# A vision tower on one core: the expert matrices read as one contiguous run per partition

## The chip, the core and the metric

The kernel runs on one core of one Trainium2 chip. The metric is the device time of one execution in microseconds (us). The core has TensorE (PE, with its weight loads shown apart as PEld), VectorE (DVE), ScalarE (ACT), GpSimd (POOL) and SyncE (SP), which here issues nearly all DMAs. On-chip memory (SBUF) has 128 partitions.

## The reference, cut to what matters

Two images of 256 patches, with a class token each, give 514 tokens of 192 features. They pass attention 0 (12 heads, top-k masked), a mixture of 16 experts with two of them per token, attention 1, and a soft mixture of 64 slots. All is in float32. The change touches the mixture of experts:

```
def step(y, params):
    W1e, b1e, W2e, b2e, ge = params
    h = gelu(jnp.einsum('bld,df->blf', x, W1e) + b1e, approximate=False)
    out = jnp.einsum('blf,fd->bld', h, W2e) + b2e
    return (y + ge[..., None] * out, None)
```

For each expert W1 is 192 x 768, b1 has 768 values and W2 is 768 x 192.

## The kernel before, in words

**Stages.** Attention 0 takes the time up to about 310 us. Then come the router (to 336 us), the experts (to about 490 us), attention 1 (to about 650 us) and the slot mixture, which streams 64 pairs of matrices from memory and ends at 859 us.

**Experts.** Every token is written to two rows of a table in memory, `expert_rows`, sorted by expert and padded so that each block of 128 rows ("tile") has one expert. There are always MT = 23 tiles. For tile j, SP reads the expert's number from `eid` and issues four DMAs into slot j % 4: W1 to `w1e` (96 partitions, L452), W2 to `w2e` (128 partitions, L453), b1 to `b1c` (L454) and the tokens to `xg` (L458, `tokens`). The slots live in buffers that the trace names v and L (W1), w2e and neg (W2) and OT (tokens). Before it loads slot j % 4 anew, SP waits for the output of tile j to be ready and stores it (L463). The four DMAs of a tile raise one semaphore.

**TensorE's order** is written out by hand. For tile j it runs `fc1` of tile j + 1, then `turn_tokens` of tile j + 2 (two transposes, L808 in the trace), then `fc2` of tile j. `fc1` is 12 matmuls: for each of 6 blocks m of 128 hidden units, and each of 2 halves k of the features, the piece of `w1e` is the stationary operand (96 partitions x 128 columns) and 128 token columns stream. Each float32 matmul is two weight loads and two MATMULs in the trace, so `fc1` is x24, recorded at L568. `fc2` is 6 matmuls, x12, with the hidden units stationary and `w2e` (192 columns) streaming. ScalarE applies gelu with the bias column `b1c[:, n, m]` between them.

**Layout of the operands.** In `w1e` partition p holds features p and 96 + p; a block m is columns m*128 to m*128 + 127, which lie side by side. In `w2e` partition p holds hidden units p, 128 + p, and so on, six rows of 192 values (768 bytes) from six places in memory. The bias arrives with the host's layout `b1e[e, p, m]`.

**Other stationary operands** are slices too. Nearly all are contiguous. Two are not: `turn_class` in attention 0 loads `Ls[...][:, :, NP]`, 12 columns (one per head) that stand 257 values, 1028 bytes, apart (the trace shows 128x12, out of cst and L or arena); and the slot stage loads `xr[:, 2*b+q, j:D:3]`, 64 columns 12 bytes apart (128x64, OT).

Of the kernel before, what the change touches and what calls it, by code (L numbers as in the profile page):

```python
# [13 lines left out]
F32 = mybir.dt.float32  # L14
# [6 lines left out]
ds = bass.ds  # L21

P = 128
# [4 lines left out]
D = 192  # L28
KP = 96
KD = D // KP  # L30
# [9 lines left out]
E, FF = 16, 768  # L40
MF = FF // P
# [39 lines left out]
def rows(t):  # L81
    return P if t < TILES - 1 else B


def cols(t):

    if t == TILES - 1:
        return slice(NP, B * NT, NT)
    a = (t // 2) * NT + (t % 2) * P
    return slice(a, a + P)  # L90


def vit_tower(nc, a):
    out = a["out"]
    xs = nc.dram_tensor("expert_rows", (MT * P, D), F32).ap()
    ys = nc.dram_tensor("expert_out", (MT * P, D), F32).ap()
    with ExitStack() as ctx:
        def sb(name, shape, dt=F32):
            return ctx.enter_context(nc.sbuf_tensor(name, shape, dt))

        def sem(name):
            return ctx.enter_context(nc.semaphore(name))
# [5 lines left out]
        def const(name, p=P):  # L108
            lo, hi = CST[name]
            return cst[0:p, lo:hi]  # L110

        ident = const("ident")
# [17 lines left out]
        def take(p, *shape):  # L130
# [6 lines left out]
            if len(shape) == 1:  # L137
# [73 lines left out]
        w1e = [flat(buf)[0:KP, n * KD * FF:(n + 1) * KD * FF].rearrange("p (k f) -> p k f", k=KD)  # L211
               for buf in (v0, L) for n in range(2)]
        w2a = [sb(f"w2e{n}", [P, MF, D]) for n in range(2)]
        w2e = [w2a[0][:, :, :], w2a[1][:, :, :]] + [
            flat(neg)[:, n * MF * D:(n + 1) * MF * D].rearrange("p (m d) -> p m d", m=MF) for n in range(2)]
        yt = [flat(neg)[:, 2 * MF * D + n * D:2 * MF * D + (n + 1) * D] for n in range(NB)]
        hT = [flat(OT0)[:, n * MF * P:(n + 1) * MF * P].rearrange("p (m n) -> p m n", m=MF) for n in range(2)]
        xg = [flat(OT0)[:, 2 * MF * P + n * D:2 * MF * P + (n + 1) * D] for n in range(NB)]
        xgT = [flat(OT0)[0:KP, 2 * MF * P + NB * D + n * KD * P:2 * MF * P + NB * D + (n + 1) * KD * P].rearrange(
            "p (k n) -> p k n", k=KD) for n in range(2)]  # L220
        b1c = sb("b1c", [P, NB, MF])
# [107 lines left out]
        bank = ctx.enter_context(nc.psum_tensor("bank", [P, 8, 512], F32))  # L329
# [33 lines left out]
        s_mw = sem("router_weights_landed")  # L363
# [9 lines left out]
        s_ew = [sem(f"expert_tile_landed_{n}") for n in range(NB)]  # L373
# [37 lines left out]
        def _(sp):  # L411
# [13 lines left out]
            for b in range(B):  # L425
# [2 lines left out]
                sp.dma_start(eyeh[r, :], a["cst"][0:H, at:at + H]).then_inc(s_wo0, 16)  # L428
            sp.dma_start(xs.rearrange("(t p) d -> p t d", p=P),
                         hb[:, 0, :].unsqueeze(1).to_broadcast([P, MT, D])).then_inc(s_xz, 16)  # L430
            sp.wait_ge(s_qps, QT)
            sp.wait_ge(s_vps, 5)
            sp.wait_ge(s_kps, 2 * C0)
# [8 lines left out]
            for n in range(RING):  # L442
                sp.dma_start(arena[:, n * SLOT:(n + 1) * SLOT], f1[n].rearrange("s p f -> (s p) f")).then_inc(s_slot[n // 4], 16)

            w1d = a["w1e"].rearrange("e (k p) f -> e p k f", p=KP)
            w2d = a["w2e"].rearrange("e (c p) d -> e p c d", p=P)
            xsd, ysd = xs.rearrange("(t p) d -> t p d", p=P), ys.rearrange("(t p) d -> t p d", p=P)

            def weights(j, n):
                e = sp.value_load(eid[0:1, j:j + 1] if isinstance(j, int) else eid[0:1, ds(j, 1)],  # L450
                                  min_val=0, max_val=E - 1)
                sp.dma_start(w1e[n], w1d[ds(e, 1)].rearrange("e p k f -> p (e k) f")).then_inc(s_ew[n], 16)  # L452
                sp.dma_start(w2e[n], w2d[ds(e, 1)].rearrange("e p c d -> p (e c) d")).then_inc(s_ew[n], 16)  # L453
                sp.dma_start(b1c[:, n, :], a["b1e"][ds(e, 1)].rearrange("e p m -> p (e m)")).then_inc(s_ew[n], 16)  # L454

            def tokens(j, n):
                src = xsd[j] if isinstance(j, int) else xsd[ds(j, 1)].rearrange("t p d -> p (t d)")
# [2 lines left out]
            def store(j, n):  # L460
                sp.wait_ge(s_ye, j + 3)
                dst = ysd[j] if isinstance(j, int) else ysd[ds(j, 1)].rearrange("t p d -> p (t d)")
                sp.dma_start(dst, yt[n]).then_inc(s_yst[n], 16)  # L463

            sp.wait_ge(s_eid, 1)
            for n in range(2):
                weights(n, n)
# [3 lines left out]
            for n in range(2, NB):  # L471
                weights(n, n)
# [93 lines left out]
        def _(pe):  # L566
            def mm(o, l, r, start=True, stop=True, **kw):
                return nc.tensor.matmul(o, l, r, start=start, stop=stop, **kw)  # L568
# [13 lines left out]
            for t in range(4):  # L582
                b, q = t // 2, t % 2
                for k in range(KD):
                    i = mm(bank[:, t, 0:D], xqb[:, k, t * P:(t + 1) * P], wqb[:, k, :], k == 0, k == KD - 1)
# [183 lines left out]
            for t in range(TILES):  # L769
                if t == TILES - 1:  # L770
                    pe.wait_ge(s_otc, 1)
                for c in range(C0):
                    i = mm(bank[0:rows(t), t, 0:D], OT0[:, c, cols(t)], wo0[:, c, :], c == 0, c == C0 - 1)
# [1 line left out]

            transpose_tiles(1)
            pe.wait_ge(s_xt, 2 * TILES)
            pe.wait_ge(s_mw, 32)
            for t in range(TILES):
                for k in range(KD):  # L780
                    i = mm(bank[0:rows(t), 5, t * E:(t + 1) * E], xT[:, k, cols(t)], wr[:, k, :], k == 0, k == KD - 1)
# [7 lines left out]
            for q in range(TILES):  # L789
                i = mm(bank[:, 5, TILES * E:(TILES + 1) * E], const("ones", rows(q)), ohs[0:rows(q), q, :], q == 0,  # L790
                       q == TILES - 1)
            i.then_inc(s_rkps, 1)
            pe.wait_ge(s_gate, 1)
            for t in range(TILES):
                i = nc.tensor.transpose(bank[0:E, 6 + t // 4, (t % 4) * P:(t % 4) * P + rows(t)], gate[0:rows(t), t, :],
                                        ident[0:rows(t), 0:rows(t)])
            i.then_inc(s_gtps, 1)
            pe.wait_ge(s_gt, 1)
            for t in range(TILES):
                i = mm(bank[0:rows(t), t, 0:D], gT[:, t, 0:rows(t)], b2e[:, :])  # L800
# [4 lines left out]
            def turn_tokens(n, turn):  # L805
                pe.wait_ge(s_ew[n], 64 * turn)
                for k in range(KD):
                    i = nc.tensor.transpose(bank[0:KP, 4 + n % 2, k * P:(k + 1) * P], xg[n][:, k * KP:(k + 1) * KP], ident)  # L808
                i.then_inc(s_gxps, 1)

            def fc1(j, n):
                pe.wait_ge(s_gx, j + 1)
                for m in range(MF):
                    for k in range(KD):
                        i = mm(bank[:, 2 * (n % 2) + m // 3, (m % 3) * P:(m % 3 + 1) * P], w1e[n][:, k, m * P:(m + 1) * P],
                               xgT[n % 2][:, k, :], k == 0, k == KD - 1)
                    if m % 3 == 2:
                        i.then_inc(s_h1ps, 1)
# [26 lines left out]
            for c in range(KD):  # L845
                for b in range(B):
                    for k in range(KD):
                        i = mm(bank[0:KP, 2 * c + b, 0:NT], wq1[:, k, D + c * KP:D + (c + 1) * KP],
                               xT[:, k, b * NT:(b + 1) * NT], k == 0, k == KD - 1)
                i.then_inc(s1_kps, 1)  # L850
            for v in range(6):
# [4 lines left out]
                for k in range(KD):  # L856
                    i = mm(bank[:, 4 + v % 2, 0:D], xT[:, k, cols(v)] if v < 4 else xc1[:, k, v - 4, :],
                           wq1[:, k, 2 * D:3 * D], k == 0, k == KD - 1)
                i.then_inc(s1_vps, 1)
            for c in range(KD):  # L860
                for k in range(KD):
                    i = mm(bank[0:KP, 6, c * B:(c + 1) * B], wq1[:, k, c * KP:(c + 1) * KP], xT[:, k, cols(4)],
                           k == 0, k == KD - 1)
# [4 lines left out]
            for b in range(B):  # L868
                for c in range(KD):
                    i = mm(bank[0:NR, 7, 0:NT], QM1[:, c, b * NR:(b + 1) * NR], kT1[:, c, b * NT:(b + 1) * NT],  # L870
                           b == 0 and c == 0, b == 1 and c == KD - 1)
# [3 lines left out]
            with pe.Fori(0, B) as b:  # L875
                for q in range(2):
                    for c in range(KD):
                        for k in range(KD):
                            i = mm(bank[0:KP, 4 + q, c * P:(c + 1) * P], wq1[:, k, c * KP:(c + 1) * KP],
                                   xT[:, k, ds(b * NT + q * P, P)], k == 0, k == KD - 1)  # L880
# [31 lines left out]
                for u in range(2 * GR):  # L912
                    g = u % GR
                    pe.wait_ge(s1_exp, b * 2 * GR + u + 1)
                    for hd in (2 * g, 2 * g + 1):
                        for k in range(2):
                            i = nc.tensor.transpose(bank[:, 4 + u % 2, (hd % 2 * 2 + k) * P:(hd % 2 * 2 + k + 1) * P],  # L917
                                                    PR1[:, hd, k * P:(k + 1) * P], ident)
# [15 lines left out]
            for t in range(TILES):  # L934
                if t == TILES - 1:
                    pe.wait_ge(s1_ct, 1)
                    pe.wait_ge(s1_vev, 6)
                    for b in range(B):
                        for c in range(KD):
# [3 lines left out]
                            i = mm(o, vc1[0:1, b, c * KP:(c + 1) * KP], PCr[0:1, b * H:(b + 1) * H], False, True)  # L943
                    i.then_inc(s1_ocps, 1)
                    pe.wait_ge(s1_otc, 1)
                for k in range(KD):
                    i = mm(bank[0:rows(t), t, 0:D], OT1[:, k, cols(t)], wp1[:, k, :], k == 0, k == KD - 1)
# [3 lines left out]
            for k in range(KD):  # L951
                i = nc.tensor.transpose(bank[0:KP, 5, k * S:(k + 1) * S], slots[:, k * KP:(k + 1) * KP], ident[0:S, 0:S])
# [4 lines left out]
            for b in range(B):  # L957
                for k in range(KD):
                    i = mm(bank[0:S, 6 + b, 0:NT], slT[:, k, :], xT[:, k, b * NT:(b + 1) * NT], k == 0, k == KD - 1)
            i.then_inc(s2_lps, 1)  # L960
            for t in range(TILES):
                for k in range(KD):
                    i = mm(bank[0:rows(t), 4, t * S:(t + 1) * S], xT[:, k, cols(t)], slT[:, k, :], k == 0, k == KD - 1)
# [7 lines left out]
            for j in range(3):  # L971
                for b in range(B):
# [3 lines left out]
                    i = mm(o, xr[0:B, 4, j:D:3], DTc[:, b, :], False, True)  # L976
# [6 lines left out]
            with pe.Fori(0, PAIRS // RING) as g:  # L983
                pe.wait_ge(s2_yg, g + 1)
                for quad in range(RING // 4):
                    pe.wait_ge(s_slot[quad], 64 * g + 64)
                    for j in range(3):
                        for half in range(2):
                            for c in range(4):
                                n = 4 * quad + c  # L990
                                i = mm(bank[32 * c:32 * c + 32, half, 0:FF // 2], YMg[:, n, j, :],
                                       arena[:, n * SLOT + j * FF + half * 384:n * SLOT + j * FF + half * 384 + 384],
                                       False, False, skip_group_check=True)
                    i.then_inc(s_free[quad], 1)
            pe.wait_ge(s2_c, 1)
            for t in range(TILES):
                i = nc.tensor.transpose(bank[:, 4 + t // 4, (t % 4) * P:(t % 4) * P + rows(t)], lgx[0:rows(t), t, :],
                                        ident[0:rows(t), 0:rows(t)])
            i.then_inc(s2_ctps, 1)
            pe.wait_ge(s2_ge, 1)  # L1000
            for k in range(MF):
                i = nc.tensor.transpose(bank[:, 6 + k // 3, (k % 3) * P:(k % 3 + 1) * P], hrow[:, k * P:(k + 1) * P], ident)
# [4 lines left out]
            with pe.Fori(0, PAIRS // RING) as g:  # L1007
                pe.wait_ge(s2_mg, g + 1)
                for quad in range(RING // 4):
                    pe.wait_ge(s_slot[quad], 64 * g + 64 * (PAIRS // RING + 1))  # L1010
                    for odd in range(2):
                        for k in range(MF):
                            for c in range(4):
                                n = 4 * quad + c
                                at = n * SLOT + (odd * MF + k) * D
                                i = mm(bank[32 * c:32 * c + 32, 2 + 2 * quad + odd, 0:D], hT2[:, k, 32 * c:32 * c + 32],
                                       arena[:, at:at + D], k == 0, k == MF - 1)
# [822 lines left out]
```

## Time and profile before

| | us |
|---|---|
| three runs | 852.1, 856.74, 862.8 (median 856.74) |
| the profiled execution, its own time | 861.05 |
| its span, first to last instruction | 859.2 |

| engine | busy us | share of the span |
|---|---|---|
| PE MATMUL | 555.4 | 65% |
| PEld | 424.7 | 49% |
| DVE | 312.8 | 36% |
| ACT | 216.0 | 25% |
| POOL | 108.8 | 13% |

The granted TensorE clock is 0.733 of full speed over the span; it is either half (0.50, 1.2 GHz) or full (1.00, 2.4 GHz). A busy share is an average over stages with different limits, so each stage has to be read by what it waits for. In a profile row, L568 is a helper through which most matmuls go; they are told apart by the tiles they read and by their shape. "96*128 96x128" means 96 partitions of 128 stationary columns, and 96 partitions of 128 streamed columns. "x24" counts instructions, and [0.36 <- DMA ...] is idle time before the group with what ended it.

### The profile page before, as it was taken

To read this page: it belongs to the slowest core of one execution; us is meant where nothing else is said; L and a number is where in the kernel's file an instruction comes from. 1 tells how busy PE (TensorE), PEld (TensorE's weight loads), DVE (VectorE), ACT (ScalarE), POOL (GpSimd) and SP (SyncE) were. 2 spreads that over 40 slices of the span, in tenths; PEclk is the share of its full clock that TensorE was granted. 3 is DMA by queue.
4 is the path that set the end of the run, shared out by engine and by line. 5 is a ranking of instruction groups with operands and counts; after the bars stand their busy time and mean duration, and the time that the engine had idled before them with its cause. 6 is when DMAs were issued, how large, how long until landed. Compare 5 with 4: busy or idle time off the path is not lost.

```text
span 859.2 us, 10711 instructions
## 1 busy us (share of the span) xinstructions
PE 555.4 (65%) x3697; PEld 424.7 (49%) x3697; DVE 312.8 (36%) x1207; ACT 216.0 (25%) x660; POOL 108.8 (13%) x133
## 2 busy tenths in 40 slices
PE   0938458593536766599889617997956656545545
PEld 0624245371326555598889615896944211223323
DVE  4188567579568143011111133333644200010001
ACT  0353463463251410133333201321422000000000
POOL 0040730621520502100000030000000000000000
PEclk9978579577555685599999958555965776777777
DMA  9000000010000058679899220000000499999994
GB/s 267 31 1 0 2 0 1 2 29 1 0 1 0 1 212 323 181 193 245 215 253 257 82 58 1 1 0 0 0 1 0 191 427 428 406 372 372 372 372 156
DMA packets 94554, 117.17 MB, mean 136 GB/s; under 512 B 6876, under 2 KB 85112, under 8 KB 90232
## 3 DMA queue, kind: packets, MB, share of 16 engines
q1 hardware_dynamic: 93624, 115.18, 41.0%
q0 software_dynamic: 896, 1.58, 0.6%
q8 instruction: 16, 0.26, 0.1%
q14 instruction: 18, 0.15, 0.0%
HBM read 111.04 MB, written 5.71 MB: 136 GB/s over the span
## 4 chain that ended last, share of the span: by engine, by line
PE 41%; DMA 19%; DVE 15%; SPq 8%; POOL 6%; issue 6%; ACT 5%; DVEq 0%; POOLq 0%; ACTq 0%
PE bank L568 36%; DMA arena<-in_fc 10%; DMA OT<-expert_rows 7%; SPq L498 4%; DVE arena L1345 3%; PE bank L917 2%; POOL L L535 2%; POOL arena L535 2%; ACT arena L1072 2%; PE bank L651 1%; DMA scb<-in_scale 1%; POOL expert_rows L555 1%; DVE arena L1418 1%; POOL L L561 1%; DVE arena L1322 1%
## 5 line engine op out<-in xcount | busy, mean ns | idle before, releaser
L568 PE MATMUL bank<-arena,v 128*32 128x384 f32 (+1 forms) x576 | 70.5, 569 | 33.0 <-DMA arena<-in_fc 33.0
L568 PE MATMUL bank<-arena,L 128*32 128x192 f32 x768 | 50.5, 444 | 47.9 <-DMA arena<-in_fc 47.9
L1159 ACT ACTIVATE OT<-bank,b1c 128x128 f32<-128x128 f32 x138 | 40.6, 365 | 105.1 <-PE bank L568 105.1
L568 PEld LDWEIGHTS bank<-arena,v 128*32 128x32 f32 (+1 forms) x576 | 30.1, 161 | 72.5 <-DMA arena<-in_fc 37.1
L568 PEld LDWEIGHTS bank<-arena,L 128*32 128x32 f32 x768 | 31.1, 150 | 67.2 <-DMA arena<-in_fc 50.8
L568 PE MATMUL bank<-xT,wq 96*128 96x128 f32 (+5 forms) x224 | 48.1, 381 | 11.7 <-ACT arena L1027 10.0
L1027 ACT ACTIVATE arena<-bank 128x512 f32<-128x512 f32 (+5 forms) x62 | 32.2, 525 | 82.1 <-PE bank L651 47.4
L568 PEld LDWEIGHTS bank<-xT,wq 96*128 96x128 f32 (+1 forms) x224 | 41.2, 245 | 18.0 <-ACT arena L1027 10.4
L568 PE MATMUL bank<-v,L 96*128 96x257 f32 x96 | 38.0, 543 | 8.9 <-DVE L L1605 8.9
L568 PE MATMUL bank<-arena 64*128 64x257 f32 (+2 forms) x146 | 33.0, 469 | 16.3 <-ACT arena L1027 16.3
L1549 DVE COPY OT<-bank 96x256 f32<-96x256 f32 x23 | 9.7, 421 | 92.0 <-PE bank L808 92.0
L1753 DVE SCALAR_TENSOR_TENSOR L<-bank,v,L 128x192 f32<-128x192 f32 x16 | 6.7, 418 | 92.7 <-PE bank L568 92.7
L568 PE MATMUL bank<-OT,v 96*128 96x128 f32 x288 | 39.4, 300 | 1.0 <-DVE OT L1549 1.0
L568 PEld LDWEIGHTS bank<-OT,v 96*128 96x128 f32 x288 | 38.5, 215 | 1.9 <-DVE OT L1549 1.9
L568 PEld LDWEIGHTS bank<-w2e,v 128*128 128x128 f32 x192 | 35.3, 263 | 2.2
L1180 ACT ACTIVATE neg<-bank,v 128x257 f32<-128x257 f32 x48 | 22.3, 470 | 54.0 <-DVE v L1612 54.0
L651 PE MATMUL bank<-cst,L 128*128 128x128 f32 x48 | 12.8, 419 | 33.7 <-POOL L L535 33.7
L575 PE MATMUL bank<-cst,xn 128*96 128x128 f32 (+1 forms) x40 | 8.0, 356 | 38.7 <-DVE xn L1259 29.1
L568 PE MATMUL bank<-w2e,v 128*128 128x16 f32 x192 | 32.3, 306 | 0.0
L568 PE MATMUL bank<-OT,L 96*128 96x128 f32 x264 | 31.3, 275 | 0.0
L568 PEld LDWEIGHTS bank<-v,L 96*128 96x128 f32 x96 | 24.6, 280 | 13.2 <-issue 9.5
L568 PEld LDWEIGHTS bank<-OT,L 96*128 96x128 f32 x264 | 30.9, 192 | 0.0
(296 smaller groups left out, 1019.4 us busy)
## 6 DMA issues: line engine op xcount, KB each, us to landing
arena<-in_fc SPq DMA_DIRECT2D x64, 1152.0 KB, 10.3
v<-in_w1e SPq DMA_DIRECT2D x12, 576.0 KB, 4.8
w2e<-in_w2e SPq DMA_DIRECT2D x12, 576.0 KB, 5.9
L<-in_w1e SPq DMA_DIRECT2D x11, 576.0 KB, 4.9
neg<-in_w2e SPq DMA_DIRECT2D x11, 576.0 KB, 5.9
expert_rows<-hb SPq DMA_DIRECT2D x1, 2208.0 KB, 11.5
OT<-expert_rows SPq DMA_DIRECT2D x23, 96.0 KB, 5.2
expert_out<-neg SPq DMA_DIRECT2D x23, 96.0 KB, 2.6
```

The costliest lines, as they stand in the source:

```text
L498: sp.dma_start(arena[:, n * SLOT:(n + 1) * SLOT].rearrange("p (s c d) -> p s c d", s=2, c=MF), f2[ds(2 * (RING * i + n), 2)].rearrange("s ...
L535: nc.gpsimd.tensor_scalar(Ls[t % 2][:, hd, :], Ls[t % 2][:, hd, :], rr0[:, hd:hd + 1], None, ALU.mult).then_inc(s_pn, 1)
L555: nc.gpsimd.indirect_dma_start(xs, bass.IndirectOffsetOnAxis(posi[0:rows(t), k, t:t + 1], 0), xn[0:rows(t), t, :], None).then_inc(s_scat, 16)
L568: return nc.tensor.matmul(o, l, r, start=start, stop=stop, **kw)
L651: i = nc.tensor.transpose(bank[:, 4 + c % 2, (2 * g + k) * P:(2 * g + k + 1) * P], Ls[t % 2][:, 2 * c + g, k * P:(k + 1) * P], ident)
L917: i = nc.tensor.transpose(bank[:, 4 + u % 2, (hd % 2 * 2 + k) * P:(hd % 2 * 2 + k + 1) * P], PR1[:, hd, k * P:(k + 1) * P], ident)
L1027: return nc.scalar.activation(o, i, ACT.Copy, scale=scale)
L1072: i = nc.scalar.activation(signs[:, n, :], negs[t % 2][:, DH + n, :], ACT.Sign, scale=-1.0, bias=thr[:, DH + n:DH + n + 1], accum_out=scnt ...
L1159: nc.scalar.activation(hT[n % 2][:, m, :], bank[:, 2 * (n % 2) + m // 3, (m % 3) * P:(m % 3 + 1) * P], ACT.Gelu, bias=b1c[:, n, m:m + 1]). ...
L1180: i = nc.scalar.activation(PR1[:, hd, :], bank[:, hd % 2 + 2 * (u % 2), 0:NT], ACT.Exp, bias=nmx1[:, u % 2, hd % 2:hd % 2 + 1], accum_out= ...
L1345: nc.vector.tensor_scalar(above[:, hd, :], neg_[:, hd, :], thr[:, hd:hd + 1], -AIM, ALU.is_gt, ALU.add, accum_out=exc[:, hd:hd + 1])
L1549: nc.vector.tensor_copy(xgT[n % 2], bank[0:KP, 4 + n % 2, 0:KD * P].rearrange("p (k n) -> p k n", k=KD)).then_inc(s_gx, 1)
```

## The change

1. W1 is read so that partition p holds features 2p and 2p + 1: 1536 adjacent values, one run of 6144 bytes, for two runs of 3072.
2. W2 is read so that partition p holds hidden units 6p to 6p + 5: one run of 4608 bytes, for six runs of 768.
3. To match, `fc1` takes hidden unit 6p + m in block m: its stationary operand is every sixth column, `m:FF:MF`, 24 bytes apart. `turn_tokens` takes features 2p + k, `k:D:KD`, 8 bytes apart.
4. b1 must follow the same order. Six new DMAs, one per m, early in SP's list, copy the host's layout element by element to a new tensor in memory, `expert_bias`, and each tile's bias is read from there, 24 bytes per partition as before. Each of the six moves 16 x 128 = 2048 separate values of 4 bytes.
5. SP waits for them (with the router's weights, on `s_mw`) before the first expert's loads, and TensorE waits for the same count before the router.

`fc2` reads `w2e[n][:, m, :]` as before: 192 adjacent values.

```diff
+    b1n = nc.dram_tensor("expert_bias", (E, FF), F32).ap()
...
+            for m in range(MF):
+                sp.dma_start(b1n[:, m * P:(m + 1) * P].unsqueeze(2), a["b1e"][:, :, m:m + 1],
+                             allow_slow_non_contiguous=True).then_inc(s_mw, 16)
...
-            w1d = a["w1e"].rearrange("e (k p) f -> e p k f", p=KP)
-            w2d = a["w2e"].rearrange("e (c p) d -> e p c d", p=P)
+            w1d = a["w1e"].rearrange("e (p k) f -> e p (k f)", p=KP)
+            w2d = a["w2e"].rearrange("e (p c) d -> e p (c d)", p=P)
+            b1d = b1n.rearrange("e (p m) -> e p m", p=P)
...
-                sp.dma_start(w1e[n], w1d[ds(e, 1)].rearrange("e p k f -> p (e k) f")).then_inc(s_ew[n], 16)
-                sp.dma_start(w2e[n], w2d[ds(e, 1)].rearrange("e p c d -> p (e c) d")).then_inc(s_ew[n], 16)
-                sp.dma_start(b1c[:, n, :], a["b1e"][ds(e, 1)].rearrange("e p m -> p (e m)")).then_inc(s_ew[n], 16)
+                sp.dma_start(w1e[n].rearrange("p k f -> p (k f)"), w1d[ds(e, 1)].rearrange("e p n -> p (e n)")).then_inc(s_ew[n], 16)
+                sp.dma_start(w2e[n].rearrange("p c d -> p (c d)"), w2d[ds(e, 1)].rearrange("e p n -> p (e n)")).then_inc(s_ew[n], 16)
+                sp.dma_start(b1c[:, n, :], b1d[ds(e, 1)].rearrange("e p m -> p (e m)")).then_inc(s_ew[n], 16)
...
+            sp.wait_ge(s_mw, 16 * (MF + 2))
             sp.wait_ge(s_eid, 1)
...
-            pe.wait_ge(s_mw, 32)
+            pe.wait_ge(s_mw, 16 * (MF + 2))
...
-                    i = nc.tensor.transpose(bank[0:KP, 4 + n % 2, k * P:(k + 1) * P], xg[n][:, k * KP:(k + 1) * KP], ident)
+                    i = nc.tensor.transpose(bank[0:KP, 4 + n % 2, k * P:(k + 1) * P], xg[n][:, k:D:KD], ident)
...
-                        i = mm(bank[:, 2 * (n % 2) + m // 3, (m % 3) * P:(m % 3 + 1) * P], w1e[n][:, k, m * P:(m + 1) * P],
+                        i = mm(bank[:, 2 * (n % 2) + m // 3, (m % 3) * P:(m % 3 + 1) * P], w1e[n][:, k, m:FF:MF],
                                xgT[n % 2][:, k, :], k == 0, k == KD - 1)
```

On SP's queue, around the first wait of attention 0 (the names in brackets are the semaphores waited for), the list before is:

```order
L429 DMA expert_rows<-hb 128x23x192
L435 DMA wq<-in_wqkv 96x1152 [waits keys0_in_psum,class_queries_in_psum,values0_in_psum,queries_in_psum]
L436 DMA wq<-in_wp 96x384
L437 DMA wr<-in_wr 96x32
L438 DMA b2e<-in_b2e 16x192
```

and with the change:

```order
L430 DMA expert_rows<-hb 128x23x192
L433 DMA expert_bias<-in_b1e 16x128x1 x6
L439 DMA wq<-in_wqkv 96x1152 [waits keys0_in_psum,class_queries_in_psum,values0_in_psum,queries_in_psum]
L440 DMA wq<-in_wp 96x384
L441 DMA wr<-in_wr 96x32
L442 DMA b2e<-in_b2e 16x192
```

The six copies stand between the clearing of the table and the loads that wait for attention 0's projections. The order of every other instruction stays.

## Rows read from the trace of the kernel before

**Rows 1.** The page, 40 slices of 21.5 us: busy tenths, clock, DMA.
```profile
PE   0938458593536766599889617997956656545545
...
PEclk9978579577555685599999958555965776777777
DMA  9000000010000058679899220000000499999994
GB/s 267 31 1 0 2 0 1 2 29 1 0 1 0 1 212 323 181 193 245 215 253 257 82 58 1 1 0 0 0 1 0 191 427 428 406 372 372 372 372 156
```

**Rows 2.** TensorE's waits from 352.2 to 490 us: total us, times, longest.
```profile
PE bank L808 <- DMA OT<-expert_rows: 26.8, 14, 15.3
```

**Rows 3.** Timeline of TensorE, experts: start us, us, group, idle before.
```profile
352.18 0.64 PE L808 MATMUL bank<-cst,OT 128*96 128x128 f32 x2 [15.26 <-DMA OT<-expert_rows]
353.32 5.49 PE L568 MATMUL bank<-OT,v 96*128 96x128 f32 x24 [0.51 <-DVE OT L1549]
...
387.62 0.42 PE L808 MATMUL bank<-cst,OT 128*96 128x128 f32 x2 [0.68 <-DMA OT<-expert_rows]
387.89 2.17 PE L568 MATMUL bank<-w2e,OT 128*128 128x192 f32 x12
389.90 2.84 PE L568 MATMUL bank<-OT,L 96*128 96x128 f32 x24
392.70 0.42 PE L808 MATMUL bank<-cst,OT 128*96 128x128 f32 x2
```

**Rows 4.** Chain of waits, issues of one tile: start us, us, what.
```profile
381.08 0.40 SPq L453
381.67 0.40 SPq L454
382.24 5.34 DMA OT<-expert_rows
```

**Rows 5.** Busy time by stretch: us, engines, PEclk, DMA share, GB/s.
```profile
353.00:365.00 12.00, 11.16 (x50) 10.72 (x51) 0.69 (x2) 2.65 (x9) 0.00 (x0) 0.50 0.81 199
366.00:409.00 43.00, 39.60 (x301) 38.45 (x300) 5.93 (x16) 16.21 (x49) 0.00 (x0) 1.00 0.87 225
294.60:294.90 0.30, 0.30 (x6) 0.12 (x2) 0.00 (x0) 0.26 (x1) 0.00 (x0) 1.00 0.00 0
525.50:525.70 0.20, 0.17 (x1) 0.12 (x2) 0.00 (x0) 0.00 (x0) 0.00 (x0) 1.00 0.00 0
322.00:331.00 9.00, 8.55 (x39) 8.44 (x39) 1.98 (x13) 0.00 (x0) 0.00 (x0) 0.50 1.01 426
13.00:185.00 172.00, 108.81 (x544) 76.15 (x545) 105.77 (x491) 75.75 (x222) 54.67 (x64) 0.76 0.07 21
```

**Rows 6.** Weight loads by source in single stretches: ns min/median/max, starts, forms.
```profile
L568 PEld LDWEIGHTS bank<-cst,arena x2: 98/105/112, 294.7 to 294.8; 128*12 128x12 f32 x2
L568 PEld LDWEIGHTS bank<-wq,QM x8: 99/103/103, 525.5 to 526.9; 96*24 96x24 f32 x8
L568 PEld LDWEIGHTS bank<-wo,OT x15: 82/85/190, 306.9 to 309.3; 128*2 128x2 f32 x12, 128*128 128x128 f32 x3
L568 PEld LDWEIGHTS bank<-OT,L x240: 190/192/193, 367.6 to 466.5; 96*128 96x128 f32 x120
L568 PEld LDWEIGHTS bank<-OT x36: 177/208/223, 662.0 to 667.8; 128*64 128x64 f32 x24, 2*64 2x64 f32 x12
L808 PEld LDWEIGHTS bank<-cst,OT x46: 123/127/203, 352.1 to 479.4; 128*96 128x96 f32 x46
```

**Rows 7.** Timeline of the weight loads, two pairs after idle: start us, us, group.
```profile
294.74 0.12 PEld L568 LDWEIGHTS bank<-cst,arena 128*12 128x12 f32 x2 [0.17 <-issue]
...
525.53 0.12 PEld L568 LDWEIGHTS bank<-wq,QM 96*24 96x24 f32 x2 [0.49 <-DVE QM L1589]
```

**Rows 8.** Timeline of TensorE where few columns stream (half clock).
```profile
656.21 4.20 PE L568 MATMUL bank<-v,xT 96*128 96x64 f32 x20
```

**Rows 9.** DMA of the page: queue, and issues with KB each, us to landing.
```profile
q1 hardware_dynamic: 93624, 115.18, 41.0%
...
OT<-expert_rows SPq DMA_DIRECT2D x23, 96.0 KB, 5.2
```

## The prediction

> **What bounds the kernel now.** I began with the slices of the page, to see which resource is busy in the stretch that the change touches. Five slices lie wholly in the experts' stage (from 365 to 473 us). There TensorE is 8 to 9 tenths busy, its clock is mostly full, and the DMA engines are 7 to 9 tenths busy while they move only 193 to 257 GB/s; in the slot mixture the same engines, as busy, move 372 to 428 [rows 1]. So the loads of the experts are inefficient, as the change supposes. The question is what a better load is worth, and for that one reads what TensorE waits for. From 352.2 to 490 us its waits for tokens come to 26.8 us in 14 times, of which 15.3 us is one wait, the first [rows 2]. That first one is the scatter of tokens and the start of the stage, which the change leaves as it is. The other 13 waits hold 26.8 - 15.3 = 11.5 us. The timeline shows the rest as solid work: a fc2, a fc1 and a turn of tokens follow each other without gap [rows 3]. The chain of waits shows how a wait comes about: fc2 ends, SP stores and issues weights and bias, the tokens are issued last and land 5.34 us later, behind the weights, and the transposes follow at 387.62, as the tokens land [rows 3, 4]. Hence TensorE bounds the stage at 0.9 of its time, and the loads own 11.5 us. That is **all that faster loads can give**, 1.3% of 861.
>
> **The change, part by part.**
>
> *The loads.* W2's runs grow from 768 to 4608 bytes, W1's from 3072 to 6144. The slot mixture has the same contrast: its first matrices land at 427 GB/s, its second, whose runs are the 768 bytes of a W2 row, at 372 [rows 1]. For 576 KB that difference is 0.2 us a tile (590 KB / 372 less 590 KB / 427), the low end. The high end is that both matrices, 1.18 MB, come at 427 GB/s, 2.8 us, where tokens now land after 5.2 [rows 9]; that is 2.4 us less, more than the mean wait of 11.5 / 13 = 0.9 us. So the gain lies between 13 x 0.2 = 2.6 us and 11.5 us. I take 11.5, because the next term makes the round of a tile longer, and then the loads have time in any case: a tile now takes 387.62 to 392.70 us, 5.1 us without a wait [rows 3], and would take over 7 against a landing of 5.2. **-11.5 us**.
>
> *The stationary operand of fc1.* This term decides. fc1 lasts from 389.90 to 392.70 us, 2.80 us for 24 loads and 24 MATMULs at full clock, 117 ns for each pair [rows 3]. What does the load alone need? Where 128 columns are loaded and only 64 stream, 20 pairs take 4.20 us at half clock, 210 ns each [rows 8], 1.64 ns per column, so at full clock some 105 ns. Load and MATMUL of fc1 are thus equally long, and the load has **no slack**: what it gains in length, fc1 gains. Does a stride lengthen it? No load 24 bytes apart is in the trace. The nearest at full clock is the class column of attention 0: 12 columns 1028 bytes apart. Its loads took 98 and 112 ns; contiguous loads of 24 columns, twice as many, took 99 and 103, and of 2 columns 82 to 85 [rows 6], all with the clock at 1.00 [rows 5]. Seen as pairs from idle, two loads of 12 spaced columns and two loads of 24 adjacent ones both take 0.12 us [rows 7]. A contiguous column costs (103 - 85) / 22 = 0.82 ns, which also gives the 190 to 192 ns of fc1's loads (85 + 126 x 0.82 = 188) [rows 6]. So a spaced column costs about twice as much, 1.64 ns. A single load gives from 1.6 ((98 - 82) / 10) to 2.7 ((112 - 85) / 10), but the second stands behind the first, so I use the pair. Then a load of fc1 needs 128 x 1.64 = 210 ns, and fc1 24 x 0.210 + 0.11 (one pair to enter) = 5.15 us, 2.35 more. At half clock the pair already takes 5.49 / 24 = 229 ns [rows 3], over the 210 that a spaced load needs, so there it costs nothing. Two of the 23 tiles run fc1 at half clock [rows 3, 5]. **21 x 2.35 = +49.4 us**. The bounds are 0 (as if a stride were free) and 21 x 24 x (2.7 x 128 - 117) ns = 115 us.
>
> On this the Trainium skill speaks against the change: "SBUF — State Buffer", section "Door 1: The DMA port swizzle", has SBUF in lines of 16 bytes, with full speed only for at least two hits per line and a penalty for each access to a new line. At 24 bytes every column is a new line, as at 1028. The 12-column row agrees with it; the page gives no other size for the sum than the row does.
>
> *The stationary operand of the transposes* has columns 8 bytes apart, and no row shows that. Its load is 127 ns for 96 columns [rows 6]. If what exceeds 85 ns doubles, it is 2 x 0.04 us a tile, 2 us in all; if not, 0. I take **+1 us**.
>
> *The six bias copies* are 6 x 2048 = 12,288 elements. A packet of SP's queue now takes 0.410 x 859.2 x 16 / 93624 = 60 ns of one engine on average [rows 9]; by that the copies occupy 16 engines for 46 us. They start at 13 us, and up to 185 us the DMA engines are 0.07 busy [rows 5]; SP's next DMA waits for attention 0 anyway. If each cost nothing it would be 0, and where the cover would end, and at what price, is the third rival. **0 us**, covered by attention 0. The waits on `s_mw` follow from the same: the router's own weights, the last of that count, are issued after 185 us and used after 310, so both waits are already met. The bias load per tile stays 24 bytes per partition. fc2's operands stay contiguous: 0.
>
> **Sum.** 861.05 + 49.4 + 1 - 11.5 = 899.95 us for the profiled execution. That one stood 861.05 - 856.74 = 4.3 us above the median of the three runs shown, so I expect a time of **895.6 us**, 4.5% more. Below, "faster" and "slower" mean by over 2% of 856.74, that is under 839.6 or over 873.9, about what these runs, 10.7 us apart, can tell from no change.
>
> **The rivals.**
>
> *A: a stride costs nothing* (the other side). The 12-column loads would be long for another reason, and fc1 stays at 2.8 us. For it: the loads of 64 columns 12 bytes apart in the slot stage show nothing amiss, but 208 ns for 64 columns [rows 6], but that stretch runs at half clock, where there is room for it. Against it: [rows 6, 7], if on a few loads only. Then the loads' term stands alone: 856.74 - 11.5 = 845, or 854 with the low end of 2.6. It decides if a spaced column costs under (117 + 11500 / (21 x 24)) / 128 = 1.09 ns; there gain and loss cancel. Of the skill's pages, "TensorE: Matmul & The Clock Gate", section "LDWEIGHTS (loading the stationary operand)", speaks for this rival: the load is the number of columns / 1.2 ns, whatever their place. For the 128 columns of fc1 that is 107 ns, near my 105, and for the 12 columns it lacks the 20 ns that the row has beyond 85.
>
> *B: the clock falls too.* fc1 would have MATMULs for about half its time, and the chip might then grant half clock for the stage, as it did when 40 matmuls of 16 streamed columns each ran before the experts, at 0.50 from 322 to 331 us [rows 5]. Against it: over a whole tile MATMULs still stream most of the time, and the clock held at 1.00 through waits of 1 us [rows 3, 5]. The turn and fc2, 2.3 us from 387.62 to 389.90, would double, and fc1 be 5.49 for 5.15: 21 x (2.3 + 0.34) = 55 us more, 951.
>
> *C: the bias copies are late.* Elements copied within memory have no row here. They would have to cost (335 - 13) us x 16 / 12288 = 419 ns each to hold back the first expert's loads, seven times the 60 of the average. At 500 ns they end at 397 us and delay everything by some 60 us; A or the forecast would then be worse by that, 915 or more.
>
> *D: the runs get longer and the loads don't get faster*, since W1 goes to 96 partitions, so that not all are served. Then A gives 854 instead of 845, and the forecast stays, as its rounds wait for no load.
>
> **How the numbers follow.** Forecast (1.3 to 2.0 ns per spaced column): 0.62, its own range 868 to 915, of which 0.60 is slower and 0.02 within 2%. The two ends: 128 x 1.3 = 166 ns is 21 x 24 x 49 ns = 25 us, hence 856.74 + 25 - 11.5 + 1 = 871; 2.0 gives 256 ns, +70 us, 916. A with D: 0.31, 0.25 within 2% and 0.06 faster, as the runs scatter. B: 0.05, slower. C: 0.02, half of it slower. So slower 0.66, same 0.28, faster 0.06. The range runs from 844, to take in A, to 915; beyond it lie B, the dearest loads up to the 115 us bound, and A's lucky runs, less than 2 in 10.
>
> **What the changed profile would show.** fc1's group (x24, 96*128) at full clock takes about 5.1 us instead of 2.8, and its weight loads about 290 ns instead of 192; at half clock both stay. A tile takes some 7.4 us instead of 5.5. Waits of the transposes for tokens, apart from the first, are gone; the loads move more bytes per busy time. The experts' stage ends near 530 us instead of 490, and all later stages shift unchanged. I am wrong if fc1 still takes 2.8 us (A), if the clock row shows 5 through the stage (B), or if the first expert load is issued later than about 335 us (C).

## The result and the profile after

| | before | changed |
|---|---|---|
| median of four runs, us | 858.6 (852.1 to 862.8) | 917.0 (908.3 to 923.1) |
| ratio of the comparable runs | 1 | 1.065, 95% interval 1.054 to 1.077 |
| profiled execution, us | 861.05 | 908.34 |
| experts' stage in the trace, us | 136.2 (352.18 to 488.35) | 187.0 (348.29 to 535.25) |

The change makes the kernel 6.5% slower. The direction and the mechanism were forecast, the size too small: 895.6 us, range 844 to 915. The median of 917.0 lies 2 us above the range; the profiled execution, and 1.065 times the 856.74 us that the forecast started from (912.8), lie within it. The ratio compares the runs without the slowest of the changed kernel, 923.1 us, which lay over 1.5% above its fastest.

The page of the changed kernel, in the same 40 slices (now 22.7 us each), against [rows 1]:

```profile
PE   0935754963375665999999963799794935555545
PEclk9968677585556855999999985855785677876677
DMA  9975000010000485555655511000000099999994
GB/s 280 2 2 1 1 1 1 1 28 1 1 0 1 187 333 159 146 166 178 180 174 166 153 28 44 1 1 0 0 1 0 7 423 429 420 372 372 372 372 169
```

The experts now take seven slices or more, TensorE is full in them, and the DMA engines are at 5 to 6 tenths where they were at 7 to 9: after the first tile nobody waits for the loads. The new work of the DMA engines, the bias copies, stands in slices 1 to 3, where the DMA row shows 9 7 5 with only 1 to 2 GB/s.

TensorE's timeline in the changed kernel, three tiles (start us, us, group), against [rows 3]:

```profile
356.10 5.72 PE L574 MATMUL bank<-OT,v 96*128 96x128 f32 x24 [0.51 <-DVE OT L1555]
...
365.65 5.46 PE L574 MATMUL bank<-OT,L 96*128 96x128 f32 x24
370.95 0.39 PE L814 MATMUL bank<-cst,OT 128*96 128x128 f32 x2
371.17 2.12 PE L574 MATMUL bank<-w2e,OT 128*128 128x192 f32 x12
373.13 5.46 PE L574 MATMUL bank<-OT,L 96*128 96x128 f32 x24
378.43 0.39 PE L814 MATMUL bank<-cst,OT 128*96 128x128 f32 x2
378.65 2.12 PE L574 MATMUL bank<-neg,OT 128*128 128x192 f32 x12
380.60 5.50 PE L574 MATMUL bank<-OT,v 96*128 96x128 f32 x24
385.90 0.63 PE L814 MATMUL bank<-cst,OT 128*96 128x128 f32 x2
386.32 3.59 PE L574 MATMUL bank<-neg,OT 128*128 128x192 f32 x12
```

fc1 (x24) lasts 5.46 us at full clock, 2.84 before. From its start to the next group it is 370.95 - 365.65 = 5.30 us, 221 ns for each load with its MATMUL. At half clock (the row at 356.10) it is 5.72, 5.49 before. The third fc2 (x12) takes 3.59 us, not 2.12: there the clock was at half. Eight of the 23 fc2 groups are over 3 us; before it was one:

```profile
410.64 3.75 PE L568 MATMUL bank<-w2e,OT 128*128 128x192 f32 x12
```

The weight loads of fc1 (ns min/median/max), the only wait for tokens that is left (us, times, longest), and two stretches (last three columns: clock, DMA share, GB/s):

```profile
L574 PEld LDWEIGHTS bank<-OT,v x288: 297/317/323, 349.4 to 521.9; 96*128 96x128 f32 x144
...
PE bank L814 <- DMA OT<-expert_rows: 15.3, 1, 15.3
...
13.00:185.00 172.00, 109.82 (x562) 76.85 (x563) 109.82 (x513) 79.01 (x233) 54.63 (x64) 0.77 0.43 24
...
366.00:409.00 43.00, 43.00 (x209) 42.99 (x210) 4.10 (x11) 10.98 (x34) 0.00 (x0) 0.96 0.59 171
```

A load of 128 columns takes 317 ns, as against 192 [rows 6]. (A load's duration overlaps that of its neighbours: before, one of 192 ns started every 112. So the price of a stride is read from start to start.) TensorE is busy for all 43 us of the stretch from 366 to 409, but the clock is 0.96 of full instead of 1.00 [rows 5].

### The profile page after: what moved, and what is told of

Its sections match the earlier page's. It is cut to its first block, busy times and chain, and to the rows that moved or that the text cites. A ratio compares the mean times of both kernels' runs of the same rounds, so it can differ in the third digit from the quotient of the medians.

```text
span 906.5 us, 10718 instructions
## 1 busy us (share of the span) xinstructions
PE 613.8 (68%) x3697; PEld 488.6 (54%) x3697; DVE 312.7 (34%) x1207; ACT 216.0 (24%) x660; POOL 108.7 (12%) x133
## 4 chain that ended last, share of the span: by engine, by line
PE 54%; DVE 14%; DMA 11%; POOL 6%; issue 5%; ACT 5%; SPq 4%; DVEq 0%; POOLq 0%; ACTq 0%
PE bank L574 49%; DMA arena<-in_fc 10%; SPq L504 4%; DVE arena L1351 3%; PE bank L923 2%; POOL arena L541 2%; POOL L L541 2%; ACT arena L1078 2%; PE bank L657 1%; POOL expert_rows L561 1%; DVE arena L1424 1%; POOL L L567 1%; DVE arena L1328 1%; PE bank L814 1%; DVE L L1611 1%
## 5 line engine op out<-in xcount | busy, mean ns | idle before, releaser
L574 PE MATMUL bank<-arena,v 128*32 128x384 f32 (+1 forms) x576 | 68.4, 554 | 34.2 <-DMA arena<-in_fc 34.2
L574 PEld LDWEIGHTS bank<-arena,L 128*32 128x32 f32 x768 | 31.0, 150 | 67.3 <-DMA arena<-in_fc 50.8
L574 PE MATMUL bank<-OT,v 96*128 96x128 f32 x288 | 66.3, 394 | 1.0 <-DVE OT L1555 1.0
L574 PEld LDWEIGHTS bank<-OT,v 96*128 96x128 f32 x288 | 65.2, 317 | 1.9 <-DVE OT L1555 1.9
L574 PE MATMUL bank<-OT,L 96*128 96x128 f32 x264 | 60.5, 386 | 0.0
L574 PEld LDWEIGHTS bank<-OT,L 96*128 96x128 f32 x264 | 59.7, 317 | 0.0
L567 POOL DMA_INDIRECT L<-expert_out,posi x10 | 9.4, 939 | 195.8 <-DMA expert_out<-neg 193.1
```

The costliest lines, as they stand in the source:

```text
L567: nc.gpsimd.indirect_dma_start(yg[0:rows(t), t, k, :], None, ys, bass.IndirectOffsetOnAxis(posi[0:rows(t), k, t:t + 1], 0)).then_inc(s_gat ...
```

## The experiments

Theory S: the stride of fc1's stationary operand is the loss. Rival L: the bias copies or the new loads cost the time. A second question came from the trace: why does the clock fall in the stage?

"Stage" below is the time from the first transposes of tokens to the end of the last fc2, read from the timeline.

### 1. The stride alone, the runs alone

Before, with the operands of the changed kernel:

```diff
-  ... xg[n][:, k * KP:(k + 1) * KP] ...      w1e[n][:, k, m * P:(m + 1) * P]
+  ... xg[n][:, k:D:KD] ...                   w1e[n][:, k, m:FF:MF]
```

> The kernel before, with its own loads, and only the operands of the changed one: fc1 takes every sixth column (24 bytes apart), the transposes every second (8 bytes). No bias copies, no new wait. It computes other hidden units than it should, since the weights lie as before. Theory S (the stride of fc1's stationary operand is the whole loss): as slow as the changed kernel, 1.055 to 1.075 times before, fc1's x24 group at 5.4 to 5.5 us instead of 2.84 at full clock, and no wait for tokens but the first. Rival L (the bias copies or the new loads cost the time): within 1% of before, fc1 at 2.84 us.

911.8 us median of four (906.5 to 915.5), beside 859.6 for the kernel before in seven runs on the same chip (834.7 to 879.1). The stage is 185.7 us, 7 of 23 fc2 groups are over 3 us, and the timeline reads:

```profile
390.85 5.46 PE L568 MATMUL bank<-OT,v 96*128 96x128 f32 x24
396.15 0.38 PE L808 MATMUL bank<-cst,OT 128*96 128x128 f32 x2
```

That is the changed kernel's fc1 and, within 1.3 us, its stage, without one of its new loads. TensorE waits for tokens once, 15.2 us at the start, as theory S expected.

The changed kernel with the same two operands put back:

> The changed kernel with its long runs, its bias copies and its waits, but the adjacent columns of before as operands of fc1 and of the transposes. It computes other hidden units than it should. Theory S: 0.985 to 0.998 of before; fc1 at 2.84 us, and of the 11.5 us of waits for tokens some or all are gone. The low end is all of them; if the loads are hardly quicker because W1 still goes to 96 partitions, some 3 us. Rival L: 1.02 or more.

860.7 us median of four (848.5 to 873.2): no difference that these runs can show, so the expected gain of up to 1.5% is not confirmed by the times. The trace shows how much of it is there. TensorE's waits for tokens (us, times, longest) and its timeline:

```profile
PE bank L814 <- DMA OT<-expert_rows: 23.5, 11, 15.3
...
396.22 0.42 PE L814 MATMUL bank<-cst,OT 128*96 128x128 f32 x2 [0.48 <-DMA OT<-expert_rows]
396.48 2.12 PE L574 MATMUL bank<-neg,OT 128*128 128x192 f32 x12
398.43 2.84 PE L574 MATMUL bank<-OT,v 96*128 96x128 f32 x24
```

fc1 is back at 2.84 us. Of 11.5 us of waits after the first, 23.5 - 15.3 = 8.2 us remain. The stage is 130.3 us against 136.2; 1.6 us of that is the one slow fc2 that is missing here. Rival L falls: with the copies, the waits and the long runs, but adjacent columns, nothing is lost.

The landings show why so little comes of the runs (SP's issues, KB each, median us to landing):

```profile
v<-in_w1e SPq DMA_DIRECT2D x12, 576.0 KB, 4.6
w2e<-in_w2e SPq DMA_DIRECT2D x12, 576.0 KB, 5.2
L<-in_w1e SPq DMA_DIRECT2D x11, 576.0 KB, 4.7
neg<-in_w2e SPq DMA_DIRECT2D x11, 576.0 KB, 5.3
```

and before:

```profile
v<-in_w1e SPq DMA_DIRECT2D x12, 576.0 KB, 4.8
w2e<-in_w2e SPq DMA_DIRECT2D x12, 576.0 KB, 5.9
```

W2 lands after 5.2 to 5.3 us (5.9 before), W1 after 4.6 to 4.7 (4.8 to 4.9 before).

### 2. The half of the change that could be kept

W1 in one run, transposes from every second column, everything else as before:

```diff
-            w1d = a["w1e"].rearrange("e (k p) f -> e p k f", p=KP)
+            w1d = a["w1e"].rearrange("e (p k) f -> e p (k f)", p=KP)
...
-                    ... xg[n][:, k * KP:(k + 1) * KP] ...
+                    ... xg[n][:, k:D:KD] ...
```

> The kernel before with one part of the change: W1 in one run of 6144 bytes per partition (features 2p and 2p + 1), the tokens transposed from every second column (8 bytes apart), fc1, W2 and bias as before. Theory S with a price that begins beyond 8 bytes: 0.985 to 1.00 of before. If the stride of 8 bytes costs the transposes as much per column as 24 bytes costs fc1 (0.04 to 0.08 us for each of 46): 1.00 to 1.005. Waits for tokens 5 to 11 us instead of 11.5.

857.1 us median of four (836.5 to 864.1), the same as before. The stage is 133.2 us; that is 3 us less than before, because only one fc1 group ran at half clock, and not two. The waits after the first are 27.2 - 15.3 = 11.9 us, no fewer than before, where 5 to 11 were expected. The transposes:

```profile
390.08 0.47 PE L808 MATMUL bank<-cst,OT 128*96 128x128 f32 x2
390.38 2.12 PE L568 MATMUL bank<-w2e,OT 128*128 128x192 f32 x12
...
L808 PEld LDWEIGHTS bank<-cst,OT x46: 165/168/203, 351.7 to 474.4; 128*96 128x96 f32 x46
```

Their load takes 168 ns for 96 columns 8 bytes apart, 127 for adjacent ones [rows 6]. Where the transposes had waited for tokens, fc2 starts 0.30 us after they do, for 0.26 before; where they had not, mostly 0.22 in both. So this stride has a price, and it is about half a microsecond in all, 0.04 us in each of 11 tiles; the longer W1 gives no more than that back.

### 3. Tokens ahead of the weights

If the waits come from the place of the tokens in the queue, the layout need not be touched. The kernel before, with the tokens issued first:

```diff
-                    weights(NB * i + n + NB, n)
                     tokens(NB * i + n + NB, n)
+                    weights(NB * i + n + NB, n)
...
-                pe.wait_ge(s_ew[n], 64 * turn)
+                pe.wait_ge(s_et[n], et0[n] + 16 * turn)
...
-            def fc1(j, n):
+            def fc1(j, n, turn):
+                pe.wait_ge(s_ew[n], 48 * turn)
                 pe.wait_ge(s_gx, j + 1)
```

> The kernel before, layout and loads unchanged, but SP issues a tile's tokens ahead of its weights and bias, with semaphores of their own, so that the transposes wait for 96 KB and fc1 for the weights. If the 11.5 us of waits come from the tokens' place behind 1.18 MB in the queue: 0.985 to 0.990 of before, about 847 us. If the stage is short of bandwidth, the wait moves to fc1, which then waits for weights: 0.995 to 1.00.

839.2 us median of four (838.5 to 843.5), on the chip where before took 859.6. That looks better than either kernel, but the seven runs of before scatter from 834.7 to 879.1 there, so it was run again with more rounds:

> Tokens first once more, unchanged, with more rounds: 0.970 to 0.985 of before; the stage about 117 us against 136.

841.1 us median of seven (840.2 to 846.4), before 858.4 on the same chip, ratio 0.980, 95% interval 0.978 to 0.982. The stage is 116.7 us in the first profile and 119.7 in the second, which had one more tile at half clock. The first one's timeline and a stretch of the second (clock, DMA share, GB/s last):

```profile
389.77 0.38 PE L809 MATMUL bank<-cst,OT 128*96 128x128 f32 x2
389.99 2.11 PE L569 MATMUL bank<-neg,OT 128*128 128x192 f32 x12
391.94 2.84 PE L569 MATMUL bank<-OT,v 96*128 96x128 f32 x24
394.62 0.39 PE L809 MATMUL bank<-cst,OT 128*96 128x128 f32 x2
...
400.00:440.00 40.00, 40.00 (x316) 39.79 (x315) 6.22 (x16) 17.02 (x52) 0.00 (x0) 1.00 1.06 282
```

A tile takes 394.62 - 389.77 = 4.85 us without any gap, and the engines of the DMA are full, at 282 GB/s instead of 225. The same loads, in runs of 768 and 3072 bytes, thus keep up. The waits were a matter of order, together with the semaphore: before, the transposes waited for all four DMAs of a tile, here for the tokens alone. No run has one of the two without the other. They were also worth more than they are listed with: in stages with two fc1 groups at half clock, 136.2 - 119.7 = 16.5 us, of which one slow fc2 is 1.6, leaves 15 us for what the view of waits gives as 11.5.

With the long W1 on top:

> Tokens first, and W1 in one run of 6144 bytes per partition with the transposes' columns 8 bytes apart. With tokens first no wait was left and the DMA engines were full. If the longer runs free nothing that is waited for: the same as tokens first within 1%. If they still help: the stage under 116.7 us.

840.8 us median of four (820.7 to 842.7), stage 116.9 us beside 116.7: the same. (Three of the four runs are at 840.3 to 842.7; the lone 820.7 has no trace.) Where nothing waits for the load, a better run buys nothing.

### 4. What a stride costs per column

Three kernels, each the kernel before with fc1's 128 columns taken 8, 12 or 16 bytes apart; for 8 bytes:

```diff
-                        i = mm(..., w1e[n][:, k, m * P:(m + 1) * P],
+                        i = mm(..., w1e[n][:, k, m * 64:m * 64 + 255:2],
```

> The kernel before with one operand changed: fc1's 128 columns are 8 bytes apart (every second value of a span of 255). It computes other hidden units than it should. Theory line (a load pays about 1.7 ns for each step to a new piece of 16 bytes, and columns in the same piece come free up to the 0.83 ns of a plain load): two columns a piece, 0.85 ns each, so fc1 stays at 2.84 to 2.95 us. Rival gap (any column that is not adjacent costs the full 1.73 ns): 5.3 to 5.5 us.

> As the last, the columns 12 bytes apart. It computes other hidden units than it should. Theory line: three pieces for four columns, 1.7 x 3 / 4 = 1.28 ns a column, 163 ns a load, so fc1 takes 24 x 0.163 + 0.16 = 4.1 us. Rival gap: 5.3 to 5.5 us. A rival by which the distance decides smoothly: about halfway between the 8-byte and the 24-byte time.

> As the last, the columns 16 bytes apart. It computes other hidden units than it should. Theory line: one piece per column, the full 1.7 ns already, fc1 5.3 to 5.5 us like at 24 bytes. A smooth price by distance: clearly under 5.3.

One fc1 at full clock of each, from the timelines, in the order 8, 12, 16 bytes:

```profile
367.80 2.98 PE L568 MATMUL bank<-OT,L 96*128 96x128 f32 x24
```

```profile
375.05 4.27 PE L568 MATMUL bank<-OT,L 96*128 96x128 f32 x24
379.15 0.38 PE L808 MATMUL bank<-cst,OT 128*96 128x128 f32 x2
```

```profile
368.75 5.72 PE L568 MATMUL bank<-OT,L 96*128 96x128 f32 x24
374.30 0.38 PE L808 MATMUL bank<-cst,OT 128*96 128x128 f32 x2
```

| columns apart | 4 bytes | 8 | 12 | 16 | 24 |
|---|---|---|---|---|---|
| fc1 at full clock, us | 2.84 | 2.98 | 4.27 | 5.72 | 5.46 |
| load, median ns | 192 | 197 | 262 | 330 | 317 |
| start to start / 24 / 128, ns a column | (0.87) | (0.92) | 1.33 | 1.81 | 1.73 |
| stage, us | 136.2 | 133.7 | 149.0 | 198.1 | 187.0 |
| fc2 over 3 us, of 23 | 1 | 1 | 0 | 11 | 8 |

(In brackets: there the MATMUL is as long as the load; 0.87 and 0.92 are 2.68 and 2.82 us, the x24 group less its last 0.16.) The 12-byte fc1 lies where the count of 16-byte pieces puts it (4.1 us expected, 4.27 measured), the 8-byte one costs 0.14 us, and a smooth price with distance is excluded, as 16 bytes cost more than 24. Why 16 bytes cost 5% more than 24, though both have one piece per column, the theory doesn't say; it stays open. These three kernels ran once each; the price is read from the 21 groups at full clock in each trace (2.98, 4.27, and 5.71 to 5.82 us for 16 bytes, the longer ones where the clock falls near their end), not from the total times (855.6, 876.5 and 921.3 us, before 853.6).

The Trainium skill, "SBUF — State Buffer", section "Door 1: The DMA port swizzle", says that two hits on a 16-byte line are needed for full speed and that each new line has a penalty. By that, 8 bytes should be free and 12 and above not. The traces agree for fc1, up to the 0.14 us. For the transposes, whose plain load is faster (127 ns for 96 columns), 8 bytes already cost 41 ns.

### 5. Why the clock falls

In the changed kernel fc1's MATMULs fill half of 221 ns, at an estimated 108 ns each: fc2's 12, with 192 columns, take 1.95 us from start to start, 0.85 ns a column. With adjacent columns, the same proportion comes from streaming 64 tokens instead of 128:

```diff
-                        i = mm(bank[:, ..., (m % 3) * P:(m % 3 + 1) * P], w1e[n][:, k, m * P:(m + 1) * P],
-                               xgT[n % 2][:, k, :], ...)
+                        i = mm(bank[:, ..., (m % 3) * P:(m % 3) * P + P // 2], w1e[n][:, k, m * P:(m + 1) * P],
+                               xgT[n % 2][:, k, 0:P // 2], ...)
```

> Tokens first, with adjacent columns, but fc1 streams only 64 of the 128 tokens of a tile, and gelu handles as many; the other half is left out. fc1's load then stays 107 ns and its MATMUL halves, the proportion that the stride gives to fc1 (221 to 107). Question: why did the clock in the changed kernel fall to half for one fc2 in three (8 of 23 over 3 us, before 1)? Theory D (a TensorE that streams for half of fc1's time is granted full speed less often): several of the 23 fc2 over 3 us here too. Rival E (it has to do with the strided reads or the longer round): no more than one, as in tokens first. fc1 about 2.7 to 2.8 us either way at full clock.

The clock stays up. One fc2 of 23 is over 3 us, the first of the stage, where the half clock of the first tiles has not yet ended; later stretches show 1.00. (The total is 844.6 us.)

```profile
365.80 4.05 PE L569 MATMUL bank<-w2e,OT 128*128 128x192 f32 x12
...
374.55 2.79 PE L569 MATMUL bank<-OT,L 96*128 96x64 f32 x24
```

So the proportion in fc1 alone is not enough. But this thin fc1 is only 2.79 us long. The next kernel runs it twice over:

```diff
+                for again in range(2):
                     for m in range(MF):
...
-                    if m % 3 == 2:
+                    if again and m % 3 == 2:
```

> As the half-streaming kernel (64 of 128 tokens, adjacent columns, tokens first), but fc1 runs all its 12 matmuls twice over, so that the thin stretch, MATMULs of 53 ns every 112, lasts 5.4 us on end instead of 2.7, as long as the strided fc1. If the clock of the changed kernel fell because TensorE streams for only half of 5.3 us on end (theory D, mended by the length of the stretch): again several of 23 fc2 groups over 3 us. If it stays at one: the fall has to do with the strided reads themselves, or with another proportion.

Nine of 23 fc2 groups are over 3 us. Timeline, and the stretches of the first and of this kernel, in that order:

```profile
370.00:400.00 30.00, 30.00 (x241) 29.95 (x240) 4.91 (x13) 11.23 (x38) 0.00 (x0) 1.00 0.96 257
400.00:440.00 40.00, 40.00 (x320) 39.86 (x319) 6.22 (x16) 14.99 (x54) 0.00 (x0) 1.00 1.07 287
```

```profile
386.13 3.60 PE L569 MATMUL bank<-w2e,OT 128*128 128x192 f32 x12
389.57 5.47 PE L569 MATMUL bank<-OT,L 96*128 96x64 f32 x48
...
400.00:440.00 40.00, 40.00 (x306) 39.98 (x305) 3.89 (x10) 8.53 (x31) 0.00 (x0) 0.91 0.67 170
440.00:460.00 20.00, 20.00 (x157) 19.99 (x156) 1.55 (x4) 3.71 (x16) 0.00 (x0) 0.91 0.65 167
```

The clock is 0.91 where the kernel with fc1 once over has 1.00, with no strided read in the stage. So a strided read is not needed for the fall: a fc1 whose MATMULs fill half of its time, as long as the strided one, brings it too. What decides is not shown, since running fc1 twice makes the thin stretch longer and also gives it a larger part of the tile; and that the changed kernel's own falls have this cause is inferred from the likeness. The 12-byte kernel, whose MATMULs fill an estimated 108 of 171 ns for 4.1 us, has no fc2 over 3 us.

## Why the prediction was right, and where it missed

**What bounds the stage: right, the size of the waits too small.** TensorE bounds it, and the loads owned 15 us, not 11.5. The sum took the idle time of the view of waits; that view counts less than a wait costs. In [rows 3] the wait before the transposes at 387.62 is listed with 0.68 us; the x24 group before it starts at 384.11, so it is 3.51 us from start to start, where the kernel with tokens first has 394.62 - 391.94 = 2.68, 0.83 us less.

**fc1's stationary operand: right, sized 10% low.** 1.64 ns a column from twelve-column loads; 1.73 measured. That is partly luck: the price came from two loads with columns 1028 bytes apart, whose single readings gave 1.6 to 2.7, and the experiments show that it is not the same at every distance (1.81 at 16 bytes). And the plain fc1 was taken as 2.80 us start to start from one round; the rounds where the tokens are early show 2.68. So the step is 5.30 - 2.68 = 2.62 us instead of 2.35, times 21 is 55 us instead of 49.4. At half clock it was put at nothing; it costs 0.2 us a group.

**The clock: the step that failed.** It stood as rival B, all or nothing, at 0.05, with the argument that MATMULs stream most of the time over a whole tile. They did, and the clock fell all the same. What happened is B in part: 8 fc2 groups at half clock instead of 1. Beyond 1.95 us each, the time of a fc2 at full clock, the eight cost 10.9 us, and six turns of tokens at half clock 1.3; before, the one slow fc2, its turn and the first fc2 cost 2.1. That is 10 us more. fc1 itself loses nearly nothing at half clock, as forecast there, which is why the fall is cheap.

**The sum, mended:** 55 + 0.5 + 10 - 15 = 50.5 us; the stage grew by 50.8. The forecast had 38.9. The profiled executions differ by only 47.3 us, since the stage starts 3.9 us earlier after the change, in a part whose work on TensorE is the same; the stage's start scatters from 348.3 to 358.1 us over all traces. The clock is the largest part of what the sum lacked, 12 us in all, and the range had no room for it: its upper end, 915, was made of dearer loads (2.0 ns a column). That 912.8 lies under it is luck.

**The transposes: +1 taken, about 0 measured.** In the changed kernel their load, 204 ns at the median, starts under the last MATMULs of fc1, and fc2 starts 0.22 us after them. The 204 ns are no price of the stride: the 16-byte kernel, whose transposes read adjacent columns, shows the same. In the kernel with W1's run alone the stride shows as 0.04 us where the transposes had waited.

**The loads: right that they cannot matter,** since the longer round takes the waits away in any case: the kernel with only the stride has none left either. By themselves the long runs take 3.3 us off the listed waits, near the low end of 2.6; rival D, that they do not get much faster, holds for W1.

**The bias copies: right, hidden.** SP's issue, and the clearing of the table ahead of them (us to landing, 11.5 before):

```profile
12.75 60.48 SPq L433 DMA_DIRECT2D expert_bias<-in_b1e x6
181.63 0.33 SPq L439 DMA_DIRECT2D wq<-in_wqkv x1
...
expert_rows<-hb SPq DMA_DIRECT2D x1, 2208.0 KB, 22.4
```

SP is held for 60 us by six issues, which the forecast did not name; its next DMA waits for attention 0 until 181 us. The engines are busy for (0.43 - 0.07) x 172 = 62 us, against 46 from the average packet, or 81 ns an element.

**Rival A is excluded** by the 317 ns of the loads, and by experiments 1 and 4.

## What to carry to other kernels

Before a layout is changed to please the DMA, look at what then reads it: a load of weights had no slack here, and columns 12 bytes apart or more made fc1 1.5 to 2.1 times as long, while the runs themselves gave a few microseconds. If an engine waits for a small transfer, ask first what stands ahead of it in the queue: issuing 96 KB before 1.18 MB, with a semaphore of its own, gave 2.0% with the same layout. And when a step makes TensorE's work thinner over several microseconds, price the clock as a share of the stage, not as a case that comes wholly or not at all.

## What was not expected of the hardware

- Stationary columns 16 bytes apart are dearer than 24 bytes apart: 1.81 to 1.73 ns a column at full clock, and 5.98 to 5.72 us for a fc1 at half clock.
- 8 bytes apart is nearly free for a plain float32 matmul (197 ns for 192) and not for a transpose (168 for 127 over 96 columns).
- The clock fell with no idle time before it. After fc1 groups of 5.5 to 5.9 us whose MATMULs filled about half of the time it went to half in every second or third tile, and the next fc2 took 3.2 to 3.6 us instead of 2.12; groups of 2.8 us with the same filling left it at full.
- Six DMAs of 2048 single values within memory hold SP's queue for 60 us.
